# Softmax probabilities scaled inside the turning product instead of by a GpSimd pass

## Chip, cores and metric

The kernel runs on one core of a Trainium2 chip. The metric is the device time of one execution in microseconds (us). The profile names the engines PE (TensorE, matrix products; PEld is its loading of the stationary operand), DVE (VectorE), ACT (ScalarE), POOL (GpSimd) and SP (SyncE, which issues transfers here).

## What is computed

A decoder layer on 2 sequences of 512 tokens with 1024 features, all in 32-bit floats: a causal self-attention with 32 heads of 32, a second attention block that reads the same tokens (causal, 16 heads of 16, with rotary positions), a write-back with learned gates, a feed-forward network, and a layer norm after each. The change lies in both attentions, whose core is the same:

```python
scores = jnp.einsum('bqhd,bkhd->bhqk', q, k) / math.sqrt(hd)
causal = jnp.tril(jnp.ones((l, l), bool))
scores = jnp.where(causal, scores, -jnp.inf)
att = jax.nn.softmax(scores, axis=-1)
out = jnp.einsum('bhqk,bkhd->bqhd', att, v)
```

## The kernel before

The program is six phases with a barrier after each. Two of them, `self_attention` (L355) and `cross_attention` (L980), share the functions that are changed. Tiles of the first are named `sa_...`, of the second `xa_...`.

**Work units.** Four heads make a group: 8 groups in the first attention, 4 in the second. A group has 8 units `u`: two sequences times four blocks of 128 queries. Block `u % 4` sees `n` = 1 to 4 blocks of 128 keys, so a unit holds 4 heads times 128 queries times `n` x 128 keys.

**One unit.** PE makes the scores `S` (L177). DVE adds the causal mask and takes the largest score of each row (L274). ACT makes the exponentials into `probs` and their row sums (L250). DVE takes the reciprocals `inverse` (L278). POOL multiplies the probabilities by them, one pass over each head (`attention_norm`, L297 to 305), and signals `probs_ready` after each two heads. PE turns the probabilities by 128 x 128 blocks, so that keys lie on partitions (`turn`, L182 to 196; the tile is `T`, with two places for four heads). Heads 0 and 1 are pair 0, heads 2 and 3 pair 1. DVE copies three of the four turned heads out of PSUM and ACT the fourth (`lift`, L229); this is `probs_t`. PE multiplies them with the values (`values`, L198, L210) into `O`, and ACT and DVE copy that out.

**Order.** Each engine has its own instruction stream, written out by hand in steps `s` and tied to the others by semaphores. PE's stream in step `s` is: scores of unit `s`; a piece of other work; pair 0 of unit `s-1`; values of unit `s-2`; another piece of other work; pair 1 of unit `s-1`. A turn of head 2 first waits until DVE has lifted head 0 of that unit, since both use the same place in `T`. DVE lifts heads 0 and 1 of unit `s-1` only after the reciprocals of unit `s`:

```python
for s in range(PV_LAG if ended else UNITS):
    if not ended:
        scores(s)
    beside(2 * s)
    late = None if ended and s >= T_LAG else behind(g, s, T_LAG)
    if late:
        turn(*late, 0)
    if at := behind(g, s, PV_LAG):
        values(*at, Q.v if s >= PV_LAG else before.v)
    beside(2 * s + 1)
    if late:
        turn(*late, 1)
```

**Work beside.** In the first attention the pieces (`beside`, L477) are the next group's projections: 14 entries of `PLAN`, twelve of them half a product of 12 matrix instructions of 512 columns (L464), two a turning of the values (L491). Steps 0 to 6 of a group have two pieces each, step 7 has none. A product starts only when ACT and DVE have taken the product before out of its one PSUM bank (L538, L586, L590). The last group has no next group, and the second attention has no such work at all. POOL also splits the weights of the group after next (L437).

Of the kernel before, what the change touches and what calls it, by code (L numbers as in the profile page):

```python
# [7 lines left out]
F32 = mybir.dt.float32  # L8
# [3 lines left out]
ALU = mybir.AluOpType  # L12
# [3 lines left out]
P = 128  # L16
# [5 lines left out]
QB = SEQ // P  # L22
BATCH = TOK // SEQ
H4 = 4
UNITS = BATCH * QB
# [15 lines left out]
RING = 2  # L41
# [63 lines left out]
def attention_buffers(sb, ps, sem, tag, split_out, out_banks):  # L105

    A = Attention()
    A.split_out = split_out
    A.probs = sb(f"{tag}_probs", [P, RING, H4, SEQ], F32)
    A.probs_t = sb(f"{tag}_probs_t", [P, RING, H4, QB, P], F32)  # L110
    A.shift = sb(f"{tag}_shift", [P, RING, H4], F32)
    A.sums = sb(f"{tag}_sums", [P, RING, H4], F32)
    A.inverse = sb(f"{tag}_inverse", [P, RING, H4], F32)
    A.S = ps(f"{tag}_S", [P, H4, SEQ], F32)
    A.T = ps(f"{tag}_T", [P, 2, QB, P], F32)
    A.O = [ps(f"{tag}_O{r}", [P, SEQ], F32) for r in range(out_banks)]
    A.scores_ready = sem(f"{tag}_scores_ready")
    A.shift_ready = sem(f"{tag}_shift_ready")
    A.exp_done = sem(f"{tag}_exp_done")
    A.inverse_ready = sem(f"{tag}_inverse_ready")  # L120
    A.probs_ready = sem(f"{tag}_probs_ready")
    A.turned = sem(f"{tag}_turned")
    A.lifted_v = sem(f"{tag}_lifted_v")
    A.lifted_s = sem(f"{tag}_lifted_s")
    A.pv_done = sem(f"{tag}_pv_done")
    A.out_hi = sem(f"{tag}_out_hi")
    A.out_lo = sem(f"{tag}_out_lo")
    A.waits_met = sem(f"{tag}_dve_waits_met")
    return A
# [6 lines left out]
def since(eng, sem, g, per_group, k):  # L136


    if k > 0 or not (isinstance(g, int) and g == 0):
        eng.wait_ge(sem, g * per_group + k)  # L140


def behind(g, s, lag):

    if s >= lag:
        return g, s - lag
    return None if isinstance(g, int) and g == 0 else (g - 1, s - lag + UNITS)


def over_groups(eng, groups, group):  # L150

    pairs = max((groups - 4) // 2, 1)
    group(0, 0)
    with eng.Fori(0, pairs) as i:
        group(2 * i + 1, 1)
        group(2 * i + 2, 0)
    for g in range(2 * pairs + 1, groups):
        group(g, g % 2)


def attention_tensor(pe, A, Q, before, C, g, ended=False, beside=nothing, inputs_ready=nothing,
                     values_ready=nothing):

    def scores(u):
        b, qb = u // QB, u % QB
        n, q0 = (qb + 1) * P, b * SEQ + qb * P  # L170
        inputs_ready(g, u)

        since(pe, A.exp_done, g, UNITS, u)
        for term, (q, k) in enumerate(Q.terms):
            for j in range(H4):
                at = 32 * j
                last = pe.matmul(A.S[:, j, 0:n], q[at:at + 32, q0:q0 + P],  # L177
                                 k[at:at + 32, b * SEQ:b * SEQ + n], start=(term == 0),
                                 stop=(term == len(Q.terms) - 1), skip_group_check=True)
        last.then_inc(A.scores_ready, 1)  # L180

    def turn(g, u, pair):  # L182
        qb = u % QB
        pe.wait_ge(A.probs_ready, g * 2 * UNITS + 2 * u + pair + 1)
        for j in (2 * pair, 2 * pair + 1):

            if j >= 2:
                since(pe, A.lifted_v, g, LIFTS_V, 3 * u + j - 1)
            elif j == 0:
                since(pe, A.lifted_v, g, LIFTS_V, 3 * u)  # L190
            else:
                since(pe, A.lifted_s, g, LIFTS_S, u)
            for kc in range(qb + 1):
                last = pe.transpose(A.T[:, j % 2, kc, :],  # L194
                                    A.probs[:, u % RING, j, kc * P:(kc + 1) * P], C.ident[:, :])
            last.then_inc(A.turned, 1)

    def values(g, u, v):  # L198
        b, qb = u // QB, u % QB

        since(pe, A.lifted_v, g, LIFTS_V, 3 * u + 3)
        since(pe, A.lifted_s, g, LIFTS_S, u + 1)
        values_ready(g, u)
        since(pe, A.out_hi, g, UNITS, u - len(A.O) + 1)
        if A.split_out:
            since(pe, A.out_lo, g, UNITS, u - len(A.O) + 1)
        for kc in range(qb + 1):
            for j in range(H4):
                at = 32 * j
                last = pe.matmul(A.O[u % len(A.O)][at:at + 32, 0:P],  # L210
                                 v[:, b * QB + kc, at:at + 32], A.probs_t[:, u % RING, j, kc, :],
                                 start=(kc == 0), stop=(kc == qb), skip_group_check=True)
        last.then_inc(A.pv_done, 1)
# [13 lines that stand above are left out]
# [67 lines left out]
            lift(dve.tensor_copy, A, *late, 2, dve)  # L294


def attention_norm(pool, A, g, u):  # L297

    n = (u % QB + 1) * P
    pool.wait_ge(A.inverse_ready, g * UNITS + u + 1)  # L300
    for j in range(H4):
        p = A.probs[:, u % RING, j, 0:n]
        last = pool.tensor_tensor(p, p, A.inverse[:, u % RING, j:j + 1].broadcast_to((P, n)), ALU.mult)  # L303
        if j % 2:
            last.then_inc(A.probs_ready, 1)


def constants(nc, sb, sem):
# [46 lines left out]
def self_attention(nc, mem, sem, C, X, scratch):  # L355
# [4 lines left out]
    with ExitStack() as ctx:  # L360
        sb, ps = mem(ctx)
# [11 lines left out]
        oh = [sb(f"oh{r}", [P, TOK], F32R) for r in range(2)]  # L373
        ol = [sb(f"ol{r}", [P, TOK], F32R) for r in range(2)]
        A = attention_buffers(sb, ps, sem, "sa", True, 1)
        bank = ps("sa_projected", [P, SEQ], F32)

# [15 lines left out]
        def has_next(g, ahead):  # L393

            return not isinstance(g, int) or g + ahead <= LAST

        with nc.Block() as block:
# [32 lines left out]
            @block.gpsimd  # L430
            def _(pool):
                def lower(n, p):

                    m = OF_PRODUCT[n]
                    raw = wraw[:, m, 0:D].rearrange("p (c n) -> p c n", c=KC)
                    pool.wait_ge(w_hi, 3 * p + n + 1)
                    pool.tensor_tensor(wl[:, m], raw, wh[:, m].bitcast(F32), ALU.subtract).then_inc(w_split, 1)  # L437

                def group(g, r):
                    for u in range(UNITS):  # L440
                        attention_norm(pool, A, g, u)
                        for n in range(3):
                            if u == SPLIT_STEP[n] // 2 and has_next(g, 2):
                                lower(n, g + 2)

                for p in range(2):
                    for n in range(3):
                        lower(n, p)
                over_groups(pool, SELF_GROUPS, group)
# [530 lines left out]
def cross_attention(nc, mem, sem, C, scratch):  # L980

    with ExitStack() as ctx:
        sb, ps = mem(ctx)
        sets = [StackedHeads(q=sb(f"xq{r}", [P, TOK], F32R), kh=sb(f"xkh{r}", [P, TOK], F32R),
                             kl=sb(f"xkl{r}", [P, TOK], F32R), v=sb(f"xv{r}", [P, NT, P], F32))
                for r in range(2)]
        out = [sb(f"y_t{r}", [P, TOK], F32) for r in range(2)]
        A = attention_buffers(sb, ps, sem, "xa", False, 2)
        loaded = [sem(f"xqkv_loaded{r}") for r in range(2)]

# [4 lines left out]
        with nc.Block() as block:  # L995
# [60 lines left out]
            @block.gpsimd  # L1056
            def _(pool):
                def group(g, r):
                    for u in range(UNITS):
                        attention_norm(pool, A, g, u)  # L1060

                over_groups(pool, X_GROUPS, group)

# [1036 lines left out]
```

## Time and profile before

| | us |
|---|---|
| Median of 3 runs (lowest, highest) | 1869.73 (1868.15, 1873.74) |
| The profiled execution's own time | 1872.31 |
| Its span from first to last instruction | 1870.6 |
| PE busy | 1479.2 (79%) |
| DVE busy | 1043.5 (56%) |
| ACT busy | 629.6 (34%) |
| POOL busy | 454.8 (24%) |
| of that, norming in the first attention (256 instructions) | 176.2 |
| of that, norming in the second attention (128 instructions) | 88.1 |

Busy shares are over the whole span, and its phases have different limits, so the stretches below are read one by one. A matmul's record covers its whole passage through the array, and the next one begins before it ends: what a series costs is the distance from start to start. The granted clock is TensorE's, as a share of 2.4 GHz; 0.5 is its lower level of 1.2 GHz, and a value between is a mean over time at both.

### The profile page before, as it was taken

The page shows a single profiled execution, that of the slowest core. Times are in us where ns is not written, and L with a number is a line of the kernel's source. Part 1 is how long each engine was busy: PE and PEld are TensorE (multiplying, and loading weights), DVE is VectorE, ACT ScalarE, POOL GpSimd, SP SyncE. Part 2 cuts the span into 40 slices and gives each one's busy share as a digit, 9 for nine tenths or more (in the row PEclk, how much of TensorE's full clock was granted, in tenths as well). Part 3 has the DMA queues.
Part 4 walks back from the last instruction along what each step waited for, and adds up shares of the span by engine and source line. Part 5 has one row for each costly group of instructions (what it writes and reads, how often), then busy time and mean ns, then how long its engine had stood idle before and what let it go on. Part 6 is the DMA issues. An engine that isn't in the chain of part 4 may idle for free. (4 is left out here: it accounts for less than half of the span.)

```text
span 1870.6 us, 25531 instructions
## 1 busy us (share of the span) xinstructions
PE 1479.2 (79%) x8898; PEld 1128.6 (60%) x8898; DVE 1043.5 (56%) x2192; ACT 629.6 (34%) x1520; POOL 454.8 (24%) x559
## 2 busy tenths in 40 slices
PE   6889879889874699626665787972899999999980
PEld 4667657666653477524443465641777777777770
DVE  2354444445454355516663767655666666666656
ACT  3344434344343211114443455543222222222210
POOL 1344433444433153304553000101000000000007
PEclk9999989999986799856676798986899999999995
DMA  4101101101000755240212520105222222222104
GB/s 157 35 8 50 58 3 57 57 14 45 23 24 26 253 175 163 85 128 30 66 44 76 194 46 23 23 23 207 86 67 67 67 67 67 67 67 67 45 9 182
DMA packets 75476, 138.15 MB, mean 74 GB/s; under 512 B 8790, under 2 KB 47720, under 8 KB 74600
## 3 DMA queue, kind: packets, MB, share of 16 engines
q1 hardware_dynamic: 74792, 132.55, 21.3%
q0 software_dynamic: 576, 4.19, 1.1%
q8 instruction: 64, 1.05, 0.2%
q14 instruction: 44, 0.36, 0.1%
HBM read 98.97 MB, written 33.55 MB: 71 GB/s over the span
## 5 line engine op out<-in xcount | busy, mean ns | idle before, releaser
L303 POOL TENSOR_TENSOR sa_probs<-sa_probs,sa_inverse 128x128 f32<-128x128 f32 (+3 forms) x256 | 176.2, 720 | 289.7 <-DVE sa_inverse L278 289.7
L464 PE MATMUL sa_projected<-xh,wh 128*128 128x512 f32 x384 | 168.2, 438 | 51.8 <-DVE v L590 15.5
L464 PE MATMUL sa_projected<-xh,wl 128*128 128x512 f32 x384 | 157.8, 411 | 1.2 <-issue 1.2
L464 PE MATMUL sa_projected<-xl,wh 128*128 128x512 f32 x384 | 157.7, 411 | 0.0
L250 ACT ACTIVATE sa_probs<-sa_S,sa_shift 128x128 f32<-128x128 f32 (+3 forms) x256 | 131.4, 525 | 74.5 <-DVE sa_shift L274 67.5
L1959 POOL TENSOR_TENSOR ffn_sum<-ffn_acc,s_down 128x1024 f32<-128x1024 f32 x8 | 22.4, 2829 | 530.6 <-DMA s_down<-in_s_down 529.3
L236 DVE COPY sa_probs_t<-sa_T 128x128 f32<-128x128 f32 (+2 forms) x192 | 87.9, 485 | 106.8 <-PE sa_T L194 106.3
L1810 ACT ACTIVATE ffn_gate<-G,ffn_scales 128x512 f32<-128x512 f32 x44 | 30.2, 688 | 340.2 <-PE U L1728 340.2
L1744 PE MATMUL Y<-ffn_hi,ffn_hh 128*128 128x512 f32 x352 | 141.4, 402 | 3.8 <-DVE ffn_acc L1874 3.8
L1728 PE MATMUL G<-x2h,ffn_hi 128*128 128x512 f32 x352 | 141.5, 402 | 3.0 <-DVE ffn_lo L1838 3.0
L274 DVE CUSTOM_DVE_ANT_0 sa_S<-sa_S,causal 128x128 f32<-128x128 f32 (+3 forms) x256 | 118.0, 523 | 40.9 <-PE sa_S L177 40.9
L1744 PE MATMUL Y<-ffn_hi,ffn_hl 128*128 128x512 f32 x352 | 139.2, 395 | 0.0
L1728 PE MATMUL G<-x2l,ffn_hi 128*128 128x512 f32 x352 | 138.9, 395 | 0.0
L1728 PE MATMUL U<-x2l,ffn_hi 128*128 128x512 f32 x352 | 137.0, 389 | 0.0
L1728 PE MATMUL U<-x2h,ffn_hi 128*128 128x512 f32 x352 | 136.9, 389 | 0.0
L194 PE MATMUL sa_T<-ident,sa_probs 128*128 128x128 f32 x640 | 103.2, 297 | 37.5 <-DVE sa_probs_t L236 37.4
L1874 DVE TENSOR_TENSOR ffn_acc<-ffn_acc,Y 128x1024 f32<-128x1024 f32 x88 | 106.5, 1220 | 45.9 <-PE Y L1744 45.9
L464 PEld LDWEIGHTS sa_projected<-xh,wh 128*128 128x128 f32 x384 | 76.3, 199 | 87.0 <-issue 42.4
L194 PEld LDWEIGHTS sa_T<-ident,sa_probs 128*128 128x128 f32 x640 | 83.3, 153 | 59.6 <-issue 29.9
L303 POOL TENSOR_TENSOR xa_probs<-xa_probs,xa_inverse 128x128 f32<-128x128 f32 (+3 forms) x128 | 88.1, 719 | 128.2 <-DVE xa_inverse L278 128.2
L194 PE MATMUL xa_T<-ident,xa_probs 128*128 128x128 f32 x320 | 72.3, 376 | 56.0 <-DVE xa_probs_t L236 55.3
L194 PEld LDWEIGHTS xa_T<-ident,xa_probs 128*128 128x128 f32 x320 | 51.2, 190 | 78.5 <-issue 70.8
(236 smaller groups left out, 3125.1 us busy)
## 6 DMA issues: line engine op xcount, KB each, us to landing
ffn_raw<-in_ffn SPq DMA_DIRECT2D x66, 512.0 KB, 3.6
wraw<-in_wqkv SPq DMA_DIRECT2D x24, 512.5 KB, 5.3
scratch_o_hi<-oh SPq DMA_DIRECT2D x8, 512.0 KB, 2.7
scratch_o_lo<-ol SPq DMA_DIRECT2D x8, 512.0 KB, 3.4
woraw<-in_wo SPq DMA_DIRECT2D x8, 512.0 KB, 5.0
oh_t<-scratch_o_hi SPq DMA_DIRECT2D x8, 512.0 KB, 4.6
ol_t<-scratch_o_lo SPq DMA_DIRECT2D x8, 512.0 KB, 6.0
x_t<-in_x SPq DMA_DIRECT2D x8, 512.0 KB, 6.3
```

The costliest lines, as they stand in the source:

```text
L194: last = pe.transpose(A.T[:, j % 2, kc, :], A.probs[:, u % RING, j, kc * P:(kc + 1) * P], C.ident[:, :])
L236: eng_copy(A.probs_t[:, u % RING, j, 0:n, :], A.T[:, j % 2, 0:n, :]).then_inc(A.lifted_s if lifted_by_scalar(j) else A.lifted_v, 1)
L250: last = act.activation(A.probs[:, s % RING, j, 0:n], A.S[:, j, 0:n], ACT.Exp, bias=A.shift[:, s % RING, j:j + 1], scale=-1.0, accum_out=A ...
L274: dve.tensor_tensor_reduce(A.S[:, j, 0:n], A.S[:, j, 0:n], C.causal[:, SEQ - n:SEQ], -scale, FAR, ALU.add, ALU.min, accum_out=A.shift[:, s ...
L303: last = pool.tensor_tensor(p, p, A.inverse[:, u % RING, j:j + 1].broadcast_to((P, n)), ALU.mult)
L464: last = pe.matmul(bank[:, :], w[:, m, c, :], x[:, c, at], start=(k == 0), stop=(k == len(terms) - 1), skip_group_check=True)
L1728: last = pe.matmul(bank[:, :], w[s][m][:, c * P:(c + 1) * P], x[:, c, at], start=(n == 0), stop=(n == len(terms) - 1))
L1744: last = pe.matmul(Y[t % 2][:, at], h[:, s, t * P:(t + 1) * P], w[s][2][:, at], start=(n == 0), stop=(n == len(terms) - 1))
L1810: act.activation(gate[:, n % 2, :], G[th][:, :], ACT.Silu, scale=scales[:, s, 0:1]).then_inc(gate_ready, 1)
L1874: dve.tensor_tensor(acc[:, t, :], acc[:, t, :], Y[t % 2][:, :], ALU.add).then_inc(added, 1)
L1959: pool.tensor_tensor(r[j][:, :].unsqueeze(1), acc[:, bass.ds(G * i + j, 1), :], s_down[:, :].unsqueeze(1), ALU.mult).then_inc(scaled, 1)
```

## The change

GpSimd no longer norms the probabilities. For each head it multiplies the identity matrix by the head's reciprocals, which gives a diagonal matrix of 128 x 128 (`inverse_diag`), whatever the number of key blocks. PE's transposes of `probs` blocks become ordinary matrix products of the same blocks with that diagonal as the moving matrix: the product turns the block and scales each query's row at once. The semaphore `probs_ready` is replaced by `diag_ready`, signalled in the same places, after heads 1 and 3. The order of the streams stays as it is; on PE each transpose gives way to one product in the same place, and on POOL each pass to one of 128 columns.

```diff
-    A.probs_ready = sem(f"{tag}_probs_ready")
+    A.inverse_diag = sb(f"{tag}_inverse_diag", [P, RING, H4, P], F32)
+    A.diag_ready = sem(f"{tag}_diag_ready")
...
-        pe.wait_ge(A.probs_ready, g * 2 * UNITS + 2 * u + pair + 1)
+        pe.wait_ge(A.diag_ready, g * 2 * UNITS + 2 * u + pair + 1)
...
-                last = pe.transpose(A.T[:, j % 2, kc, :],
-                                    A.probs[:, u % RING, j, kc * P:(kc + 1) * P], C.ident[:, :])
+                last = pe.matmul(A.T[:, j % 2, kc, :], A.probs[:, u % RING, j, kc * P:(kc + 1) * P],
+                                 A.inverse_diag[:, u % RING, j, :], start=True, stop=True, skip_group_check=True)
...
-def attention_norm(pool, A, g, u):
+def attention_diagonals(pool, A, C, g, u):
 
-    n = (u % QB + 1) * P
     pool.wait_ge(A.inverse_ready, g * UNITS + u + 1)
     for j in range(H4):
-        p = A.probs[:, u % RING, j, 0:n]
-        last = pool.tensor_tensor(p, p, A.inverse[:, u % RING, j:j + 1].broadcast_to((P, n)), ALU.mult)
+        last = pool.tensor_tensor(A.inverse_diag[:, u % RING, j, :], C.ident[:, :],
+                                  A.inverse[:, u % RING, j:j + 1].broadcast_to((P, P)), ALU.mult)
         if j % 2:
-            last.then_inc(A.probs_ready, 1)
+            last.then_inc(A.diag_ready, 1)
```

## Rows read from the trace of the kernel before

**Rows 1.** Stretches: length; PE, PEld, DVE, ACT, POOL busy (count); PEclk, DMA.

```profile
70.00:537.00 467.00, 407.19 (x3284) 311.27 (x3284) 225.96 (x747) 195.41 (x623) 190.79 (x234) 0.95 0.09 32
537.00:592.00 55.00, 39.01 (x414) 28.29 (x414) 32.82 (x113) 24.18 (x87) 26.05 (x36) 0.72 0.05 20
834.00:1016.00 182.00, 122.46 (x1216) 83.70 (x1216) 107.97 (x384) 88.14 (x320) 88.06 (x128) 0.69 0.14 43
```

**Rows 2.** Groups by line and shape: count, busy us, mean ns, idle before.

```profile
L194 PE MATMUL sa_T<-ident,sa_probs 128*128 128x128 f32 x640 | 103.2, 297 | 37.5 <-DVE sa_probs_t L236 37.4
L194 PE MATMUL xa_T<-ident,xa_probs 128*128 128x128 f32 x320 | 72.3, 376 | 56.0 <-DVE xa_probs_t L236 55.3 <-POOL xa_probs L303 0.5
L210 PE MATMUL sa_O<-sa_probs_t,v 128*32 128x128 f32 x1280 | 50.7, 288 | 0.7 <-DVE sa_probs_t L236 0.7
L303 POOL TENSOR_TENSOR sa_probs<-sa_probs,sa_inverse 128x512 f32<-128x512 f32 x64 | 64.5, 1040 | 80.5 <-DVE sa_inverse L278 80.5
L303 POOL TENSOR_TENSOR sa_probs<-sa_probs,sa_inverse 128x128 f32<-128x128 f32 x64 | 23.6, 399 | 31.4 <-DVE sa_inverse L278 31.4
```

**Rows 3.** Timeline of PE (start, length, both us) in two stages.

```profile
512.83 1.04 PE L194 MATMUL sa_T<-ident,sa_probs 128*128 128x128 f32 x8
513.79 0.86 PE L210 MATMUL sa_O<-sa_probs_t,v 128*32 128x128 f32 x24
...
724.11 1.92 PE L823 MATMUL R<-read_w,xt_t 128*128 128x96 f32 x16
725.87 0.82 PE L831 MATMUL T<-ident,yn 128*128 128x128 f32 x6
```

**Rows 4.** Timeline of PE: every wait of one group of heads, in brackets.

```profile
207.39 0.49 PE L464 MATMUL sa_projected<-xh,wh 128*128 128x512 f32 x1 [1.83 <-DVE v L590]
...
216.11 0.50 PE L464 MATMUL sa_projected<-xh,wh 128*128 128x512 f32 x1 [0.94 <-DVE ql L586]
...
225.71 0.50 PE L464 MATMUL sa_projected<-xh,wh 128*128 128x512 f32 x1 [0.98 <-DVE kl L586]
...
245.37 0.51 PE L464 MATMUL sa_projected<-xh,wh 128*128 128x512 f32 x1 [0.62 <-DVE ql L586]
...
254.12 0.87 PE L194 MATMUL sa_T<-ident,sa_probs 128*128 128x128 f32 x6 [0.57 <-DVE sa_probs_t L236]
...
258.36 1.51 PE L194 MATMUL sa_T<-ident,sa_probs 128*128 128x128 f32 x6 [2.79 <-DVE sa_probs_t L236]
```

**Rows 5.** Timeline of all engines, two steps of the second attention.

```profile
874.80 0.18 DVE L278 RECIPROCAL xa_inverse<-xa_sums 128x4 f32<-128x4 f32 x1 [0.96 <-ACT xa_probs L250]
874.90 1.01 DVE L236 COPY xa_probs_t<-xa_T 128x384 f32<-128x384 f32 x2
875.06 4.03 POOL L303 TENSOR_TENSOR xa_probs<-xa_probs,xa_inverse 128x512 f32<-128x512 f32 x4 [3.60 <-DVE xa_inverse L278]
...
875.59 1.05 PE L194 MATMUL xa_T<-ident,xa_probs 128*128 128x128 f32 x6 [2.40 <-DVE xa_probs_t L236]
...
876.57 0.48 PE L177 MATMUL xa_S<-xkh,xq 32*128 32x128 f32 x4
...
877.20 1.97 PE L194 MATMUL xa_T<-ident,xa_probs 128*128 128x128 f32 x8
...
879.09 1.11 PE L210 MATMUL xa_O<-xa_probs_t,xv 128*32 128x128 f32 x24
...
880.39 1.16 PE L194 MATMUL xa_T<-ident,xa_probs 128*128 128x128 f32 x8 [0.19 <-DVE xa_probs_t L236]
```

**Rows 6.** Stretches, turns (xa_T) alone: length, PE busy (count), PEclk, DMA.

```profile
941.20:944.40 3.20, 2.65 (x12) 0.50 0.62 179
944.60:947.80 3.20, 1.45 (x11) 1.00 0.01 3
```

**Rows 7.** PE's waits in the second attention: us in total, times, longest.

```profile
PE xa_T L194 <- DVE xa_probs_t L236: 55.3, 27, 3.0
PE xa_T L194 <- POOL xa_probs L303: 0.5, 2, 0.3
```

More of the change, by code:

```diff
@@ L440, in group @@
                     for u in range(UNITS):
-                        attention_norm(pool, A, g, u)
+                        attention_diagonals(pool, A, C, g, u)
                         for n in range(3):
@@ L1059, in group @@
                     for u in range(UNITS):
-                        attention_norm(pool, A, g, u)
+                        attention_diagonals(pool, A, C, g, u)
                 over_groups(pool, X_GROUPS, group)
```

## Prediction, made before the changed kernel ran

> **What bounds the kernel now.** The page comes first (the table above): PE is busy 79% of the span, POOL 24%, so the pass that goes is on the idlest engine and the work that comes is on the busiest. The phases differ, so I read stretches next [rows 1]. In the first attention's seven groups with projections beside them (70 to 537 us) PE is busy 407.19 of 467 us at a granted clock of 0.95: PE's own stream sets that time. In the first attention's last group (537 to 592 us) and in all of the second attention (834 to 1016 us) PE is busy only 71% and 67% and the clock is 0.72 and 0.69: there a chain over several engines sets it. What a block costs comes from the groups by line [rows 2] and from PE's timeline [rows 3], PE's waits in one group of heads from its timeline [rows 4], the chain from a timeline of all engines [rows 5], and whether POOL is ever waited for from the waits [rows 7].
>
> The chain reads like this [rows 5]. Reciprocals of unit 3 at 874.80, DVE's two lifts of unit 2 from 874.90, PE's pair 1 of unit 2 at 875.59, scores of unit 4 at 876.57, and from them again masks, exponentials and reciprocals. POOL norms unit 3 from 875.06 on, beside that. Pair 0 of unit 3 starts at 877.20, right behind the scores, so POOL was in time; in 182 us PE waits for POOL 0.5 us, for DVE's lifts 55.3 us [rows 7].
>
> **What goes.** POOL's 256 and 128 passes (176.2 and 88.1 us, in the table) become 384 of 128 columns at 399 ns [rows 2]: 153 us, so 111 us less. All of it lies beside other work. A wide unit's first pass takes 1040 ns [rows 2], so its diagonals are there earlier, but the one that waits is PE, and its waits are worth 0.5 us. I count **-0.5 us**; the bounds are 0 and about -5 (0.5 per group in the last five groups, and some in the first seven).
>
> **What a block costs.** Both attentions together turn 960 blocks (8 and 4 groups, 8 units, 4 heads, 2.5 blocks on average). A transpose leaves one matmul record: 640 and 320 [rows 2]. The products with the values are ordinary 32-bit products, and just as many stand in the program, 640 in the first attention, but they leave 1280 records [rows 2]. So an ordinary 32-bit product is run as two, each with its own weight load, and each turned block will be two records. The price of a record: eight transposes take 0.96 us from 512.83 to 513.79, 0.12 each. The nearest ordinary product has the same 128 x 128 stationary operand and 96 moving columns: sixteen records take 1.76 us, 0.110 each [rows 3]. I take 0.22 per block in place of one record of 0.11 to 0.12, so **+0.11 us per block** at full clock. Bounds: 0.10 (0.22 less 0.12) and 0.12 (two transposes for one). At half clock it doubles: eight transposes in 1.89 us [rows 5].
>
> The Trainium skill, "TensorE: Matmul & The Clock Gate", section Terms, calls transpose mode 4x faster for 32-bit floats. By that a block would cost four transposes, and the sum below would be about +257 us instead of +70. The two records per product speak for a factor of two; no row shows this very shape.
>
> **First attention, seven groups with projections.** A group has 80 blocks: +8.8 us on PE. Some of it shrinks PE's waits [rows 4]. Before the wait for DVE's v (1.83) stands pair 0 of 2 blocks; before ql (0.94) 4 blocks; before kl (0.98) 6; before the second ql (0.62) pair 1 of 2 blocks; and before the last wait for a lift (2.79) pair 0 of 6 blocks. The engine waited for works at its own pace, so these 20 blocks cost nothing: -2.2 us. The wait of 0.57 does not help: what delays its step, pair 1 of unit 5, delays scores 7 as well, and the 2.79 hangs on those. Net 6.6 per group, times 7: **+46 us**. Were the clock at full all the time, this would be all. It is at 0.95, that is half for 47 us, 6.7 per group, and that lies behind the 2.79 wait: the six blocks there took 1.51 against 0.87 at 254.12. Their extra is counted double: 6 x 0.11 x 7 = **+5 us**.
>
> **The five groups without projections** (one, and the second attention's four). Here pair 0 and the values run while PE would wait for the lift, 2.40 us before 875.59, so pair 0 is covered. Pair 1 is on the chain: 40 blocks per group. Where is the cover thin? Behind unit 3, whose pair 0 has 8 blocks: the next wait is only 0.19 us, at 880.39 [rows 5]. One end: the clock stays about 0.70. Then 40 x 0.11 / 0.70 = 6.3, and unit 3 twice, 2 x (8 x 0.157 - 0.19) = 2.1: +8.4 per group. Other end: more work keeps the clock at full. Then pair 1 is 80 records at 0.11 = 8.8 against 40 x 0.12 / 0.70 = 6.9 now, +1.9; the scores (0.63 us at half clock for the narrowest unit, 876.57 to 877.20) give back 0.3 in each of 8 units for the 60% of time now at half, -1.5; unit 3 is covered again. That is about 0. I take the middle, +4, because PE gets busier but still waits a lift's time in most steps: 5 x 4 = **+20 us** (bounds 0 and 42).
>
> What raises the clock? From 941.2 to 944.4 us, at 0.50, PE spent 2.65 of 3.20 us on turns, and right behind, from 944.6 us, the clock was granted in full [rows 6]. So turns have their part in raising it, and the change adds little of a new kind. The Trainium skill, same page, section PE-mode transpose, says that transposes do not count as a busy PE and that the full clock does not engage for them. The row differs; by the Trainium skill's page, products in their place would bring the full clock, and that case is rival A.
>
> **Sum.** 46 + 5 + 20 - 0.5 = +70 us. The profiled execution took 1872.3 us by its own time (span 1870.6); it lies 2.6 above the median of the three runs. 1872.3 + 70.5 - 2.6 = **1940 us**.
>
> **Rivals.**
> - A: the clock comes to full and stays. For it: PE's waits shrink everywhere. Against: a wait of a lift's chain, over 1.5 us, stays in most steps. The five groups cost 0, the seven 46, less some of the 47 us at half clock (at most half, 23; I take 10, net of the 5): about 1905 to 1916, say 1910.
> - B: the clock stays where it is, and unit 3 sticks out. For it: the waits that stay. 46 + 5 + 42 = 93: 1963. With half clock throughout those groups pair 1 is 80 x 0.22 = 17.6 against 6.9, and unit 3 adds about 3: 14 per group, 70 in all, 1991.
> - C: four records' time per block. Extra 4 x 0.11 - 0.12 = 0.32; 25.6 per group; waits take 5.1; 20.5 x 7 = 143, and the five groups (17.8 + 5) x 5 = 114. That is +257, about 2127. Against it: the record counts. It is the case of the Trainium skill's factor of 4, above.
> - D, not slower: the product turns a block at a transpose's pace, one record of 0.12, because moving and stationary operand are as large as before. Then only POOL's part is left, 0 to -5: 1865 to 1870. It decides where the extra per block falls below 0.01 us (the sum scales with it, 70 us at 0.11, and 5.6 us are 0.3%, about what a measurement of this kernel can tell from no change). Against it: every ordinary 32-bit product here leaves two records. That POOL's pass is shorter is true in every case and decides none.
>
> **How the numbers follow.** Forecast 0.60, A 0.15, B 0.17, C 0.03, D 0.05. The range leaves out C, D and the worse part of B: 1908 to 1975. Faster by over 0.3%: 0.02, within: 0.03 (both D); slower: 0.95.
>
> **What would show it.** Right: 1280 and 640 records on the lines of the turn in place of 640 and 320, some 0.11 from start to start at full clock; all of POOL's passes at about 400 ns and no gain from them; the waits for v, ql and kl shorter by 0.2 to 0.7 us; the first seven groups about 51 us longer, the second attention about 16; the other phases unchanged. Wrong: 960 records or 0.06 from start to start (D), a clock over 0.9 in the second attention (A) or under 0.7 (B), a lift or an exponential that waits anew.

## The result, and the profile after

The changed kernel takes 1917.32 us (median of 4 runs, 1915.77 to 1920.59), against 1869.96 us before in the same comparison: ratio 1.0253, 95% interval 1.0231 to 1.0275. It is 47 us slower; the forecast was 70 slower, in a range of 38 to 105.

By stage, from PE's timeline. The seven groups run from the first scores of group 0 to the first scores of the last group, that one to its last product with values, the second attention from its first scores to its last such product.

| us | before | changed | difference | forecast |
|---|---|---|---|---|
| seven groups, projections beside them | 479.2 | 508.1 | +29.0 | +51 |
| last group of the first attention | 52.0 | 54.4 | +2.4 | +4 |
| second attention | 181.3 | 194.9 | +13.6 | +16 |
| all else in the span | 1158.1 | 1156.7 | -1.4 | 0 |
| span | 1870.6 | 1914.1 | +43.5 | |

The page's first part, busy time by engine, of the changed kernel: PE has 84 us more, POOL 123 us less than before.

```profile
PE 1563.4 (82%) x9858; PEld 1239.6 (65%) x9858; DVE 1046.4 (55%) x2192; ACT 631.8 (33%) x1520; POOL 332.1 (17%) x559
```

Groups by line and shape (count, busy us, mean ns, idle before it), to be read against [rows 2]: twice as many records of the turn on PE, and all of POOL's passes at 399 ns.

```profile
L195 PE MATMUL sa_T<-sa_inverse_diag,sa_probs 128*128 128x128 f32 x1280 | 170.2, 281 | 30.5 <-DVE sa_probs_t L237 30.1
...
L195 PE MATMUL xa_T<-xa_inverse_diag,xa_probs 128*128 128x128 f32 x640 | 111.5, 334 | 37.4 <-DVE xa_probs_t L237 37.1 <-POOL xa_inverse_diag L302 0.2
...
L302 POOL TENSOR_TENSOR sa_inverse_diag<-ident,sa_inverse 128x128 f32<-128x128 f32 x256 | 94.2, 399 | 394.8 <-DVE sa_inverse L279 394.8
...
L302 POOL TENSOR_TENSOR xa_inverse_diag<-ident,xa_inverse 128x128 f32<-128x128 f32 x128 | 47.0, 398 | 180.0 <-DVE xa_inverse L279 180.0
```

PE's timeline, first attention at full clock, against [rows 3]: sixteen records for eight blocks, 1.88 us from 537.71 to 539.59, 0.118 each, where eight transposes took 0.96.

```profile
537.71 1.95 PE L195 MATMUL sa_T<-sa_inverse_diag,sa_probs 128*128 128x128 f32 x16
539.59 0.86 PE L211 MATMUL sa_O<-sa_probs_t,v 128*32 128x128 f32 x24
```

PE's timeline, every wait of one group, against [rows 4]. The waits for v, ql, kl and the second ql are now 1.59, 0.47, 0.29 and 0.39 in place of 1.83, 0.94, 0.98 and 0.62. That is 0.24, 0.47, 0.69 and 0.23 less, where 0.22, 0.44, 0.66 and 0.22 were counted on. The last wait for a lift is 2.32 in place of 2.79, and the 0.57 ahead of it has gone from this list. The first row is the same place one group earlier: there the twelve records took 2.93 at a granted clock of 0.50, here they took 1.60 at 1.00.

```profile
199.68 2.93 PE L195 MATMUL sa_T<-sa_inverse_diag,sa_probs 128*128 128x128 f32 x12 [2.32 <-DVE sa_probs_t L237]
...
217.70 0.50 PE L464 MATMUL sa_projected<-xh,wh 128*128 128x512 f32 x1 [1.59 <-DVE v L590]
...
226.66 0.50 PE L464 MATMUL sa_projected<-xh,wh 128*128 128x512 f32 x1 [0.47 <-DVE ql L586]
...
236.72 0.50 PE L464 MATMUL sa_projected<-xh,wh 128*128 128x512 f32 x1 [0.29 <-DVE kl L586]
...
259.10 0.51 PE L464 MATMUL sa_projected<-xh,wh 128*128 128x512 f32 x1 [0.39 <-DVE ql L586]
...
272.81 1.60 PE L195 MATMUL sa_T<-sa_inverse_diag,sa_probs 128*128 128x128 f32 x12 [2.32 <-DVE sa_probs_t L237]
```

Stretches, against [rows 1] (length; PE, PEld, DVE, ACT, POOL busy with counts; granted clock, DMA share, GB/s): the same three stages, moved to where they lie now. The granted clock went from 0.95 to 0.99, from 0.72 to 0.94, and from 0.69 to 0.79. The forecast had reckoned with little of this, and it lies 23 us above the result.

```profile
70.00:566.00 496.00, 456.50 (x3820) 373.12 (x3820) 229.10 (x746) 196.97 (x619) 122.10 (x236) 0.99 0.08 30
566.00:622.00 56.00, 41.77 (x516) 34.73 (x516) 32.03 (x111) 23.34 (x83) 12.85 (x36) 0.94 0.05 20
864.00:1059.00 195.00, 154.60 (x1536) 126.11 (x1536) 107.85 (x384) 87.90 (x319) 47.03 (x128) 0.79 0.14 40
```

PE's waits in the second attention, against [rows 7]: 37.1 us for lifts in place of 55.3, and for POOL still next to nothing. One of the forecast's signs of being wrong shows, though small: in the second attention ACT's exponentials wait 4.3 us in seven waits for PE's turns, where it was one wait of 1.2.

```profile
PE xa_T L195 <- DVE xa_probs_t L237: 37.1, 31, 2.6
...
PE xa_T L195 <- POOL xa_inverse_diag L302: 0.2, 1, 0.2
```

### The profile page after: what moved, and what is told of

The parts are those of the page before. It is cut to its first block and busy times, and to the rows that moved or that the text cites. A ratio compares the mean times of both kernels' runs of the same rounds, so it can differ in the third digit from the quotient of the medians.

```text
span 1914.1 us, 27451 instructions
## 1 busy us (share of the span) xinstructions
PE 1563.4 (82%) x9858; PEld 1239.6 (65%) x9858; DVE 1046.4 (55%) x2192; ACT 631.8 (33%) x1520; POOL 332.1 (17%) x559
## 5 line engine op out<-in xcount | busy, mean ns | idle before, releaser
L464 PE MATMUL sa_projected<-xh,wh 128*128 128x512 f32 x384 | 163.1, 425 | 40.9 <-DVE v L590 13.9
L195 PE MATMUL sa_T<-sa_inverse_diag,sa_probs 128*128 128x128 f32 x1280 | 170.2, 281 | 30.5 <-DVE sa_probs_t L237 30.1
L195 PEld LDWEIGHTS sa_T<-sa_inverse_diag,sa_probs 128*128 128x128 f32 x1280 | 162.4, 195 | 46.9 <-issue 26.2
L302 POOL TENSOR_TENSOR sa_inverse_diag<-ident,sa_inverse 128x128 f32<-128x128 f32 x256 | 94.2, 399 | 394.8 <-DVE sa_inverse L279 394.8
L464 PE MATMUL sa_projected<-xh,wl 128*128 128x512 f32 x384 | 153.2, 399 | 0.0
L464 PE MATMUL sa_projected<-xl,wh 128*128 128x512 f32 x384 | 152.9, 398 | 0.0
L195 PE MATMUL xa_T<-xa_inverse_diag,xa_probs 128*128 128x128 f32 x640 | 111.5, 334 | 37.4 <-DVE xa_probs_t L237 37.1
L195 PEld LDWEIGHTS xa_T<-xa_inverse_diag,xa_probs 128*128 128x128 f32 x640 | 97.6, 235 | 55.5 <-issue 53.4
L275 DVE CUSTOM_DVE_ANT_0 xa_S<-xa_S,causal 128x128 f32<-128x128 f32 (+3 forms) x128 | 59.0, 523 | 52.0 <-PE xa_S L178 52.0
```

Of the source, the lines that this page charges most:

```text
L195: last = pe.matmul(A.T[:, j % 2, kc, :], A.probs[:, u % RING, j, kc * P:(kc + 1) * P], A.inverse_diag[:, u % RING, j, :], start=True, stop ...
L275: dve.tensor_tensor_reduce(A.S[:, j, 0:n], A.S[:, j, 0:n], C.causal[:, SEQ - n:SEQ], -scale, FAR, ALU.add, ALU.min, accum_out=A.shift[:, s ...
L302: last = pool.tensor_tensor(A.inverse_diag[:, u % RING, j, :], C.ident[:, :], A.inverse[:, u % RING, j:j + 1].broadcast_to((P, P)), ALU.mult)
L464: last = pe.matmul(bank[:, :], w[:, m, c, :], x[:, c, at], start=(k == 0), stop=(k == len(terms) - 1), skip_group_check=True)
```

## Experiments

Two theories stood after the result. **Busy**: each block costs one more record, partly covered by waits, and PE, having less idle time, is granted the full clock for longer, which pays back a part; it does not matter what PE does in that time. **Kind**: the clock rose because ordinary products raise it and transposes do not. Of transposes the Trainium skill says so (TensorE: Matmul & The Clock Gate, section PE-mode transpose): the full clock does not engage for them, and they do not count as a busy PE in the same way. All ratios are to the kernel before.

**1. The product alone.** GpSimd's pass is kept, and PE multiplies by the identity.

```diff
-                last = pe.transpose(A.T[:, j % 2, kc, :],
-                                    A.probs[:, u % RING, j, kc * P:(kc + 1) * P], C.ident[:, :])
+                last = pe.matmul(A.T[:, j % 2, kc, :], A.probs[:, u % RING, j, kc * P:(kc + 1) * P],
+                                 C.ident[:, :], start=True, stop=True, skip_group_check=True)
```

> The kernel before, with GpSimd's pass kept and each transpose replaced by an ordinary product with the identity: the product alone, without the diagonals. If the two records per block are the whole cost and GpSimd's shorter pass is worth nothing: 1917 us, within 4, at a granted clock of 0.90 to 0.91, and 1280 and 640 records. If the shorter pass gave something back in the changed kernel, this one is slower than it, 1921 to 1930 us.

Measured: 1921.59 us, ratio 1.0273 (1.0250 to 1.0297). The whole slowdown is PE's. By its time alone the run lies at the edge of the second case (1921 to 1930); its 4 us above the changed kernel are within the two intervals and settle nothing on GpSimd. The stages do: 508.2, 54.4 and 195.4 us here, 508.1, 54.4 and 194.9 in the changed kernel. The rest of the difference lies in phases that neither edit touches (1159.1 and 1156.7). The next run takes GpSimd's part by itself.

**2. GpSimd's part alone.** The changed kernel with its product turned back into a transpose.

```diff
-                last = pe.matmul(A.T[:, j % 2, kc, :], A.probs[:, u % RING, j, kc * P:(kc + 1) * P],
-                                 A.inverse_diag[:, u % RING, j, :], start=True, stop=True, skip_group_check=True)
+                last = pe.transpose(A.T[:, j % 2, kc, :],
+                                    A.probs[:, u % RING, j, kc * P:(kc + 1) * P], C.ident[:, :])
```

> GpSimd's part of the change alone: diagonals in place of norming passes, PE transposes as before and waits for the diagonals. The diagonals are not used, so the probabilities are left unnormed. By the prediction's term it is worth -0.5 us, 0 to -5 at most: 1866 to 1871 us. If GpSimd were on the path, its 111 us would show: under 1860.

Measured: 1871.56 us, ratio 0.9997 (0.9987 to 1.0006). A lighter GpSimd is worth nothing that can be measured here.

**3. Two transposes per block.** As many records as the changed kernel, but none an ordinary product.

```diff
-                last = pe.transpose(A.T[:, j % 2, kc, :],
-                                    A.probs[:, u % RING, j, kc * P:(kc + 1) * P], C.ident[:, :])
+                for _ in range(2):
+                    last = pe.transpose(A.T[:, j % 2, kc, :],
+                                        A.probs[:, u % RING, j, kc * P:(kc + 1) * P], C.ident[:, :])
```

> The kernel before, with each transpose issued twice: two records per block as in the changed kernel, but transposes, and no ordinary product. Theory 'busy' (the clock follows how long PE is busy, whatever it does): as the changed kernel, 1915 to 1930 us, clock over the span 0.90 to 0.91, little half clock left in the first seven groups. Rival 'kind' (products raise the clock and transposes do not, the Trainium skill's rule in TensorE: Matmul & The Clock Gate, section PE-mode transpose): the clock stays at 0.88 or falls, the seven groups' half-clock stretches of 6.8 us stay, and the extra records cost double in them: 1945 to 1965 us.

Measured: 1912.87 us, ratio 1.0215 (1.0186 to 1.0245): 2 us under the range of "busy", 32 under that of "kind". Its stretches, same columns as above, seven groups, last group, second attention:

```profile
70.00:566.00 496.00, 454.57 (x3826) 362.07 (x3827) 229.92 (x747) 196.88 (x619) 192.76 (x236) 0.98 0.08 30
566.00:622.00 56.00, 42.08 (x496) 34.31 (x499) 31.60 (x109) 23.34 (x83) 24.22 (x35) 0.89 0.05 20
867.00:1058.00 191.00, 135.62 (x1536) 105.41 (x1536) 107.97 (x384) 87.87 (x319) 88.06 (x128) 0.88 0.14 42
```

The clock column reads 0.98, 0.89 and 0.88: up from 0.95, 0.72 and 0.69 with transposes alone. The seven groups take 508.0 us, the changed kernel's 508.1. "Kind" falls.

**4 and 5. Filling the waits.** The kernel before, with useless work on PE ahead of the products with values, where PE would wait for a lift. It is sized per step to fit the wait at full clock, and goes to the output bank, which the values overwrite. Once as transposes:

```diff
+FILL, FILL_7 = (4, 8, 14, 14), 12
...
-    def values(g, u, v):
+    def values(g, u, v, records=0):
...
+        for _ in range(records):
+            pe.transpose(A.O[u % len(A.O)][:, 0:P], C.ident[:, :], C.ident[:, :])
         for kc in range(qb + 1):
...
-            values(*at, Q.v if s >= PV_LAG else before.v)
+            records = 0 if ended else FILL[s % QB] if beside is nothing else FILL_7 * (s == UNITS - 1)
+            values(*at, Q.v if s >= PV_LAG else before.v, records)
```

> The kernel before, with useless transposes of the identity put where PE waits for a lift: 12 in step 7 of the seven groups, and 4, 8, 14 or 14 in each step of the five groups without projections, written to the output bank ahead of the values' products. They are meant to fit the waits at full clock. Theory 'busy': half clock goes, about -3 us for each of seven groups and -2 to -4 for each of five: 1830 to 1845 us, clock 0.92 or more. Rival 'kind': no clock is gained, and where they run at half clock they stick out: 1870 to 1890 us.

and once as half as many ordinary products of identity and identity, so as many records:

> The same places filled with half as many ordinary 32-bit products of identity and identity, so as many records. Theory 'busy': as the filling transposes, 1830 to 1845 us. Rival 'kind': here the clock rises, 1830 to 1845 us, and the filling transposes stay at 1870 to 1890. A third way, that PE's waits are too short to hold the filling: slower than 1870 us with both.

Measured: 1844.59 us with transposes, ratio 0.9859 (0.9837 to 0.9881); 1846.65 with products, ratio 0.9863 (0.9842 to 0.9883). Both beat the kernel before by 1.4%, with more work on PE, and alike; the second is 2 us above its range. The second attention in one stretch, first of the filling transposes, then of the filling products:

```profile
820.00:987.00 167.00, 127.04 (x1516) 97.59 (x1516) 107.80 (x384) 88.01 (x319) 88.07 (x128) 0.95 0.16 46
```

```profile
825.00:993.00 168.00, 129.49 (x1516) 101.47 (x1516) 107.58 (x384) 88.29 (x320) 88.06 (x128) 0.94 0.15 44
```

From its first scores to its last product with values it takes 167.9 and 168.9 us in place of 181.3, at a clock of 0.95 and 0.94 in place of 0.69 [rows 1]. With transposes the seven groups are shorter by 10.3, the last group by 3.3 and the second attention by 13.4 us. So half clock cost the kernel before at least 27 us in the attentions, and this is what the changed kernel got a part of back.

**6. The changed kernel, filled.** Same edit, with (0, 6, 12, 12) and 10 transposes, as its waits are shorter.

> The changed kernel with useless transposes in what is left of its waits: 10 in step 7 of the seven groups, and 0, 6, 12, 12 in the steps of the five groups. Theory 'busy': the second attention still has some 83 us at half clock; they go, about -11 us there, -2 in the last group of the first attention and -2 before: about 1902 us. Against the filled kernel before (1844.6) that leaves the records' own price at nearly full clock on both sides: 46 + 5 x 2 = 56 us or a little more, where the changed kernel showed 47 with the clock's gift. Rival: its waits are too short for the filling, 1917 to 1930 us.

Measured: 1905.49 us, ratio 1.0173 (1.0156 to 1.0191), 3 us above the forecast for it and clear of the rival. Now both kernels can be laid side by side where the granted clock is 1.00 in both. PE's timeline, the scores that open four steps and the next one, in the second attention of the filled kernel before:

```profile
858.55 0.33 PE L180 MATMUL xa_S<-xkh,xq 32*128 32x128 f32 x4
...
863.22 0.39 PE L180 MATMUL xa_S<-xkh,xq 32*128 32x256 f32 x4
...
867.37 0.45 PE L180 MATMUL xa_S<-xkh,xq 32*128 32x384 f32 x4
...
872.58 0.51 PE L180 MATMUL xa_S<-xkh,xq 32*128 32x512 f32 x4
...
873.96 1.69 PE L211 MATMUL xa_O<-ident 128*128 128x128 f32 x14
...
878.83 0.33 PE L180 MATMUL xa_S<-xkh,xq 32*128 32x128 f32 x4
```

and of the filled changed kernel:

```profile
905.82 0.33 PE L181 MATMUL xa_S<-xkh,xq 32*128 32x128 f32 x4
...
911.34 0.39 PE L181 MATMUL xa_S<-xkh,xq 32*128 32x256 f32 x4
...
915.75 0.45 PE L181 MATMUL xa_S<-xkh,xq 32*128 32x384 f32 x4
...
921.40 0.50 PE L181 MATMUL xa_S<-xkh,xq 32*128 32x512 f32 x4
...
928.31 0.33 PE L181 MATMUL xa_S<-xkh,xq 32*128 32x128 f32 x4
```

From one start to the next, four steps: 4.67, 4.15, 5.21, 6.25, then 5.52, 4.41, 5.65, 6.91. Two heads of 4, 1, 2 and 3 blocks turned in pair 1 of each step make 8, 2, 4 and 6 blocks, and the steps are longer by 0.85, 0.26, 0.44 and 0.66: 0.11 per block, and nothing for pair 0. In the first attention the last full group with projections (first scores to first scores) takes 65.34 and 71.93 us, at full clock in both: 6.6 more, the forecast's figure.

**7 and 8. One pair at a time.** The product with the identity for one of the two pairs.

```diff
+                if pair == 0:
+                    last = pe.matmul(A.T[:, j % 2, kc, :], block, C.ident[:, :], start=True, stop=True,
+                                     skip_group_check=True)
+                else:
+                    last = pe.transpose(A.T[:, j % 2, kc, :], block, C.ident[:, :])
```

> Ordinary product with the identity for pair 0 only (heads 0 and 1), transposes for pair 1, GpSimd's pass kept. By the prediction's steps pair 0 is covered in the five groups, and in the seven 18 of its 40 blocks per group fall into waits: 7 x 22 x 0.11 = +17 us by records, less what the clock gives back (10 to 20 us): 1860 to 1878 us. Rival, that a record costs the same wherever it stands: half of +47, 1893 us.

> The other half: ordinary product for pair 1 only. By the prediction's steps only 2 of its 40 blocks per group are covered in the seven groups, 7 x 38 x 0.11 = +29 us, and in the five groups none, 5 x 40 x 0.11 to 0.157 = +22 to +31, less a smaller gift of the clock (5 to 15): 1905 to 1925 us. Rival, the same price everywhere: 1893 us.

Measured: 1880.79 us for pair 0, ratio 1.0045 (1.0027 to 1.0062), 3 us above its range; 1921.70 us for pair 1, ratio 1.0262 (1.0245 to 1.0280), inside its range. The rival's 1893 is off both. As many blocks, 480 each, cost 8 us in one place and 49 in the other. By stage pair 0 adds 9.8, -0.8 and 1.5 us, pair 1 adds 24.2, 5.6 and 22.2. Second attention, pair 0 and pair 1:

```profile
842.00:1026.00 184.00, 131.83 (x1376) 101.76 (x1376) 108.36 (x384) 88.16 (x320) 88.04 (x128) 0.80 0.16 43
```

```profile
863.00:1067.00 204.00, 140.05 (x1376) 106.33 (x1376) 107.98 (x384) 87.66 (x319) 88.02 (x128) 0.76 0.14 39
```

Both together cost less than their sum, 47 against 57. In the second attention the granted clock is 0.80 with pair 0 and 0.76 with pair 1, beside 0.79 of the changed kernel and 0.95 of the filled kernel before. Run 1 differs from the run with pair 1 only in that pair 0 has products too. With these additional records its second attention is shorter, 195.4 us in place of 203.5, at a clock of 0.85 (a stretch that ends 4 us before the stage does):

```profile
867.00:1058.00 191.00, 139.24 (x1484) 112.45 (x1488) 107.02 (x383) 87.03 (x317) 88.04 (x128) 0.85 0.14 41
```

So pair 0's records, which lie in waits, act there as the filling does.

**9. More filling.** The kernel before, with (6, 12, 20, 20) and 16 transposes.

> The kernel before with more useless transposes in the same waits: 16 in step 7 of the seven groups and 6, 12, 20, 20 in the steps of the five groups, against 12 and 4, 8, 14, 14 at 1844.6 us. Theory 'busy': the half clock that is left there (some 40 us, a part of it at the start of a stage or at a loop's end, where no filling stands) shrinks a little, 1838 to 1845 us. If the filling has reached the length of the waits, it sticks out: 1848 to 1860 us.

Measured: 1840.63 us, ratio 0.9839 (0.9810 to 0.9868): the fastest seen here, 1.6% under the kernel before. Against the smaller filling the intervals overlap. By stage it takes 465.6, 47.3 and 167.9 us, 31.7 less than the kernel before in all three.

## Where the prediction held and where it failed

- **Two records per block, 0.11 more at full clock**: held. The records doubled, and the filled kernels differ by 0.11 per block of pair 1. The factor of four that the Trainium skill gives for 32-bit transposes (TensorE: Matmul & The Clock Gate, Terms) is two in these rows, against an ordinary product: 1.88 us and 0.96 for eight blocks. The measurement decides.
- **Which waits take it up**: held. The four waits for evictions shrank by what was counted, within 0.03 us, and a group that is at full clock in both filled kernels is 6.5 to 6.6 us longer. Between runs 9 and 6 the seven groups together differ by 40 us in place of 46: the first, with no group ahead of it, by 4.8, and the third and fourth, in which some half clock is left, by 3.4 and 5.8. Pair 0 is covered in the five groups, pair 1 is not; runs 7 and 8 show it.
- **GpSimd's pass, -0.5 us**: held; run 2 measured no gain. POOL's busy time fell by 123 us where 111 were counted: the forecast added up single passes of 399 ns, and the records of passes overlap (94.2 us for 256).
- **The clock in the seven groups, +5 us**: failed, and in sign. The forecast kept the half clock behind the wait of 2.79 us and charged its six blocks double. In fact, as the waits got shorter, most of it went: from 49 us at half clock in the seven groups to 14, the clock from 0.95 to 0.99 [rows 1]. The seven groups came out at +29 in place of +51. In the seventh group before, step 0 took 11.31 us and step 7, which has the 2.79 wait, 7.28; the filled kernel before (run 4) needs 9.01 and 6.68, so half clock cost about 2.9 there. The changed kernel's 10.83 and 7.13 are its steps at full clock (10.84 and 7.13 filled). Over all seven, run 9's filling takes 13.6 us from the kernel before and run 6's takes 2.4 from the changed one: the clock gave back 11 where the forecast charged 5, and with the 40 for the records that is the +29.
- **The clock in the five groups, taken midway, +20 us**: right in kind, 16 measured. The middle was a choice between two ends and not a sum, so that it came this near is in part luck. At nearly full clock on both sides (run 6 against run 9) the price is 5.5 for the last group and 4.4 for one of the second attention. The end that the forecast put at about 0, full clock in the changed kernel alone, is +5 for all five (run 6 against the kernel before).
- **Rival A**, full clock throughout, named 1910, and the result is nearer to it than to the forecast. It came true in the first attention and only in part in the second, where the clock is 0.79. **Rival D** is excluded by the record counts, **C** by the time of a block, and **B** by the clock.

The sum as it turned out, by the three stages: runs 9 and 6 differ by 40.1 + 5.5 + 17.4 = 63 us, the records at nearly full clock. Filling takes 31.7 us from the kernel before and 13.5 from the changed kernel, so 18 came back, and 63 - 18 = 45, the three stages of the table. This splits the measured difference and does not test it; with run 4 in place of run 9 it reads 58.4 and 13.5.

What stays open: why two transposes per block leave the second attention at 190 us where two records of a product leave it at 195. The clock over the stage does not decide it. It is 0.88 there, and with products 0.85 in run 1 and 0.79 in the changed kernel, though these two are equally long (195.4 and 194.9 us): the fourth step of the third group, for one, takes 7.40 us in both, 4.4 of it at half clock in the changed kernel and 1.3 in run 1. So not every microsecond at half clock costs time.

## What to carry to other kernels

Count the records that an instruction leaves in a trace before it takes another's place: here a 32-bit product that also scales is twice a 32-bit transpose, and moving work from an idle engine to the busiest one must pay for that. Price work by its place: as many blocks cost 8 us as pair 0, most of it ahead of a wait, and 49 as pair 1. And where a stage runs at a mean clock under 1, ask what the clock gives back when the waits get shorter, as a term with a sign of its own; useless work in the waits shows how much it is.

## What was not expected of the hardware

Work that nobody reads made the kernel 1.4 to 1.6% faster, and it was the same whether transposes or ordinary products did it (1844.6 and 1846.7 us). This differs from the Trainium skill's sentence that transposes do not count as a busy PE in the same way (TensorE: Matmul & The Clock Gate, section PE-mode transpose): here the second attention went from a clock of 0.69 to 0.95 on added transposes alone.
